# Gram products of a kNN kernel: one chunk of each batch as whole fp32 products, the parts of the points on VectorE, and weights' and relu's parts at other places

## The chip, the cores and the metric

The kernel runs on one core of a Trainium2 chip. The metric is the time of one execution on the device, in microseconds. Before the change the median of three runs is 366.45 us (366.42 to 366.62).

## What is computed

There are 4 batches. In each, `ctx_4096` gives 512 points with 1601 coordinates, and `x` gives 256 channels for each of the 512 points.

```
d2[n,m] = |p_n|^2 + |p_m|^2 - 2 p_n . p_m       gram of 512 x 512 over 1601 coordinates
idx     = top_k(-d2, 8)                         8 nearest points of each point, itself among them
twice, with the same four weights, for i in 0..3:
    p      = where(points >= 0, points, 0.01 * points)
    points = (Wc[i] p + sum over the 8 neighbours of Wn[i] p) / 9 + points
```

Centre and neighbour weights are the same matrix (`fside`), so a layer is: relu, one product with the weights, one product with the adjacency matrix (neighbours plus the point itself), and an addition to the state. Two calls with four blocks make 8 layers for each of 4 batches, 32 layer steps.

## The kernel before

**Accuracy by parts.** Values are fp32, while the products are done in fp32r, which keeps fewer bits. So each operand is taken apart: a high part (value times `LEAN`, rounded to fp32r), the rest (value minus high part), and from it a low part (rest times 64) and a mixed part (high minus 4096 times rest). High and low products go to the main sums in PSUM, mixed products to the mixed sums; `gram_and_diagonals` puts both together.

**The gram.** The 1601 coordinates of a batch are 12 tiles of 128 and a rest of 65. Two tiles are a pair (`k` = 0 to 5, 512 KB), two pairs are a chunk. Only ten of the sixteen 128 x 128 blocks are computed (`BLOCKS_OF`): per tile and per kind of part there are four products, two of 256 and two of 384 columns. A chunk is 16 products of each kind, 48 in all. Four raw slots hold pairs; a part's slot is freed by `chunk_used` (TensorE has done the mixed products of the chunk), the raw slot of a pair when its low and mixed parts are written. SyncE issues all loads, one after the other, and waits in that order (`load_pair`, L224).

**Who makes the parts.** ScalarE: high (L506) and low (L514). POOL: the rest (L275) of the pairs 0, 2, 4, 5 and of the rest unit. VectorE: the rest (L642) of pairs 1 and 3, and every mixed part (L651). Each engine runs its instructions in the written order.

**Order of a batch on TensorE** (L441): high, low and mixed products of chunk 0, 1, 2, then the rest unit (L348). Between them stand, for the batch before: `turn_neighbours`, `square_row` and `turn_distances`. The first product of a batch waits for `copy_main` of the batch before, with which ScalarE reads the main sums (L520). After the four grams come the layer steps.

**ScalarE in the grams** (L577): copy of the gram before, high parts, low parts, `copy_low`, and for the next batch its first two high parts, `neighbour_marks(b-1, 0)`, the low parts, `neighbour_marks(b-1, 1)`. Only then the next `copy_main`. The marks wait for VectorE's `neighbours` (L713, L715).

**A layer step s** takes batch b and layer l from `STEPS`, a list worked out at build time; a batch comes up again three or more steps later. TensorE: `y_step(s)` (high and low products of weights and relu parts, 16, L409 and L411; then 8 mixed products, L422), then `out_step(s-1)` (16 products with the adjacency matrix, L433). `y_step` waits for `y_rest` of the step before, since that reads the same main sums; the mixed products wait for `r_mixed(s)` and `y_lo(s-1)`. ScalarE: `relu_parts(s+1)` and then `y_high(s)` (L574). `relu_parts(n)` works in two halves of relu (L566) and high part (L569); each half waits for the state of the last step of that batch and for POOL's low part of part n-1, because there is one `relu` buffer. The parts have three buffers. POOL: `relu_low` (L287). VectorE: `split_y(s)` (y_rest L727, y_lo L731), first half of the state of step s-1 (L739), `relu_mixed(s+1)` (L665), second half.

```
            for s in range(B * LAYERS):
                if 2 <= s + 1 <= LAST_STEP:
                    relu_parts(s + 1)
                y_high(s)
```

Of the kernel before, what the change touches and what calls it, by code (L numbers as in the profile page):

```python
# [25 lines left out]
def knn_blocks_kernel(nc: bass.Bass, x: bass.AP, ctx_4096: bass.AP, fside: bass.AP, out: bass.AP):  # L26
    fp32 = mybir.dt.float32
# [28 lines left out]
    UNITS = PAIRS + 1  # L56
    LOW_ON_VECTOR = (1, 3)
# [8 lines left out]
    with es:  # L66
# [8 lines left out]
        raw, g_high, g_low, g_mixed = [], [], [], []  # L75
        with ExitStack() as points:
            for half in range(2):
                for name, parts, dt in (("raw", raw, fp32), ("g_high", g_high, fp32r), ("g_low", g_low, fp32r),
                                        ("g_mixed", g_mixed, fp32r)):
                    parts.append(points.enter_context(nc.sbuf_tensor(f"{name}_{half}", [P, 2, 2, N], dt)))  # L80
        r_low = sb("r_low", [P, 3, CH, N], fp32r)
# [60 lines left out]

        def out_at(s):
            return FIRST_WIDE if s < ENTER or s % 2 == 0 else SECOND_WIDE
# [10 lines left out]
        def lows_on_vector(b, k):  # L155

            return b * len(LOW_ON_VECTOR) + sum(1 for j in LOW_ON_VECTOR if j <= k)

        def lows_on_pool(b, k):
            return b * UNITS + k + 1 - lows_on_vector(b, k)  # L160

# [12 lines left out]
        pair_in = [sem(f"pair_in_{n}") for n in range(4)]  # L174
        rest_in = sem("rest_in")
# [6 lines left out]
        pool_rest_ready = sem("pool_rest_ready")  # L182
        dve_rest_ready = sem("dve_rest_ready")
        g_low_ready = sem("g_low_ready")
        g_mixed_ready = sem("g_mixed_ready")
        chunk_used = sem("chunk_used")
# [36 lines left out]
        def _(sp):  # L223
            def load_pair(b, k):  # L224
                before = b * PAIRS + k - 4
                if before >= 0:

                    done = before // PAIRS * UNITS + before % PAIRS + 1
                    sp.wait_ge(g_low_ready, done)
                    sp.wait_ge(g_mixed_ready, done)  # L230
                src = ctx_4096[b, 0:KT * P, :].rearrange("(p t) c -> p t c", t=KT)
                sp.dma_start(unit(b, k, raw, rest_raw), src[:, 2 * k:2 * k + 2, :]).then_inc(pair_in[slot_of(b, k)], 16)

            def load_rest(b):
                if b > 0:
                    sp.wait_ge(g_low_ready, b * UNITS)
                    sp.wait_ge(g_mixed_ready, b * UNITS)
# [32 lines left out]
        def _(pool):  # L270
            def points_rest(b, k):

                pool.wait_ge(g_high_ready, b * UNITS + k + 1)
                points = unit(b, k, raw, rest_raw)
                nc.gpsimd.tensor_tensor(points, points, unit(b, k, g_high, rest_high).bitcast(fp32), ALU.subtract)\  # L275
                    .then_inc(pool_rest_ready, 1)

            def chunk_rests(b, units):
                for k in units:
                    if k not in LOW_ON_VECTOR:  # L280
                        points_rest(b, k)

# [16 lines left out]
            chunk_rests(0, (0, 1))  # L299
            for b in range(B):  # L300
                chunk_rests(b, (2, 3))
                chunk_rests(b, (4, 5, 6))
                if b < B - 1:
                    chunk_rests(b + 1, (0, 1))
# [4 lines left out]
        def _(pe):  # L309
            def gram_tiles(b, k, stationary, moving, first, start, stop):  # L310

                for n, i in enumerate(ROWS):
                    if start and b > 0:
                        pe.wait_ge(main_copied if first == MAIN_BANK else gram_ready, (b - 1) * NB + FREED[n])
                    for t, tile in enumerate(stationary):
                        mm = nc.tensor.matmul(sums_of(i, first), tile[:, i * P:(i + 1) * P], row_of(i, moving[t]),  # L316
                                              start=(start and t == 0 and i < NB - 1), stop=stop)
# [498 lines left out]
```

## Time and profile before

| | |
|---|---|
| median of three runs | 366.45 us |
| the profiled execution's own time | 365.1 us |
| its span (first to last instruction) | 363.3 us |
| TensorE (PE) busy | 326.5 us, 90% |
| weight loads (PEld) | 297.4 us, 82% |
| VectorE (DVE) busy | 278.9 us, 77% |
| ScalarE (ACT) busy | 190.1 us, 52% |
| POOL busy | 133.1 us, 37% |
| loads of `raw` | 24 of 512 KB, landing after 4.4 us at the median |

The profile is one execution, so its times are held against its own span. In its rows L316 is line 316 of the kernel; `busy` is the time in which an engine executes, and the time behind a bracket or a bar is the idle time before an instruction with what ended it. Matmuls overlap each other: the distance between starts is the rate, not the duration of one.

### The profile page before, as it was taken

How to read it: one execution, taken by the hardware profiler on the slowest of the kernel's cores; microseconds unless marked ns; L12 is line 12 of the kernel's file. 1: busy time of each engine (PE TensorE's matmuls, PEld its weight loads, DVE VectorE, ACT ScalarE, POOL GpSimd, SP SyncE). 2: the span in 40 equal slices, each digit the busy share in tenths (PEclk: the TensorE clock that was granted, in tenths of full speed). 3: DMA queues.
4: the chain of work that ended last, by engine and by line, in shares of the span. 5: the costliest groups of instructions: out<-in, count | busy, mean ns of one | idle time of the engine just before them, and what ended most of it. 6: DMA issues, size and time to landing. Idle time of an engine off the chain costs nothing.

```text
span 363.3 us, 5144 instructions
## 1 busy us (share of the span) xinstructions
PE 326.5 (90%) x2024; PEld 297.4 (82%) x2024; DVE 278.9 (77%) x329; ACT 190.1 (52%) x273; POOL 133.1 (37%) x96
## 2 busy tenths in 40 slices
PE   3997797599399958799899999999999999999996
PEld 3996797599399947688788878898888888888984
DVE  2789989869895957488894786968868777959773
ACT  4678375574466456344745635536263646355410
POOL 5372272227026243142532432515152524425200
PEclk9999999699979969899999999999999999999999
DMA  6684062443320000000000000000000000000033
GB/s 246 195 287 168 7 200 87 132 163 127 100 88 2 0 0 3 0 1 2 1 2 0 2 0 2 0 2 1 0 2 0 2 0 3 0 2 0 0 117 115
DMA packets 7167, 18.68 MB, mean 51 GB/s; under 512 B 612, under 2 KB 1892, under 8 KB 7144
## 3 DMA queue, kind: packets, MB, share of 16 engines
q1 hardware_dynamic: 7144, 18.36, 15.1%
q8 instruction: 16, 0.26, 0.3%
q14 instruction: 7, 0.06, 0.1%
HBM read 16.26 MB, written 2.10 MB: 51 GB/s over the span
## 4 chain that ended last, share of the span: by engine, by line
PE 44%; DVE 6%; ACT 3%; issue 1%; DVEq 1%
PE wide L433 26%; PE wide L422 7%; PE wide L411 6%; PE wide L409 6%; DVE y_rest L727 2%; DVE y_lo L731 2%; DVE r_mixed L665 1%; DVE state L739 1%; ACT y_hi L574 1%; ACT relu L566 1%; DVEq L714 1%; ACT adj L542 0%; ACT r_high L569 0%; PE wide L395 0%; DVEq L730 0%
## 5 line engine op out<-in xcount | busy, mean ns | idle before, releaser
L287 POOL TENSOR_TENSOR r_low<-relu,r_high 128x512 fp32r<-128x512 f32 x64 | 83.4, 1318 | 140.1 <-ACT r_high L569 140.1
L433 PE MATMUL wide<-adj,y_hi 128*128 128x512 f32 (+1 forms) x260 | 101.8, 393 | 0.8 <-DVE state L739 0.8
L433 PE MATMUL wide<-adj,y_lo 128*128 128x512 f32 (+1 forms) x260 | 101.7, 392 | 0.0
L727 DVE TENSOR_TENSOR y_rest<-wide,y_hi 128x1024 f32<-128x1024 f32 x32 | 39.1, 1223 | 47.1 <-ACT y_hi L574 47.1
L409 PE MATMUL wide<-w_high,r_high 128*128 128x256 f32 x256 | 64.3, 289 | 1.5 <-DVE y_rest L727 1.5
L275 POOL TENSOR_TENSOR raw<-raw,g_high 128x1024 f32<-128x1024 f32 x16 | 38.5, 2417 | 68.9 <-ACT g_high L506 68.9
L411 PE MATMUL wide<-w_low,r_low 128*128 128x256 f32 x256 | 63.7, 286 | 0.0
L574 ACT CAST y_hi<-wide 128x1024 fp32r<-128x1024 f32 x32 | 32.3, 1008 | 58.8 <-PE wide L411 58.8
L566 ACT ACTIVATE relu<-state 128x512 f32<-128x512 f32 x64 | 40.2, 628 | 35.8 <-DVE state L739 30.0
L433 PEld LDWEIGHTS wide<-adj,y_hi 128*128 128x128 f32 x260 | 48.9, 188 | 11.4 <-DVE state L739 1.2
L433 PEld LDWEIGHTS wide<-adj,y_lo 128*128 128x128 f32 x260 | 49.0, 188 | 10.2
L316 PE MATMUL wide<-g_high 128*128 128x256 f32 (+1 forms) x192 | 35.9, 347 | 19.9 <-ACT gram L520 14.1
L409 PEld LDWEIGHTS wide<-w_high,r_high 128*128 128x128 f32 x256 | 49.8, 194 | 2.9 <-issue 1.7
L411 PEld LDWEIGHTS wide<-w_low,r_low 128*128 128x128 f32 x256 | 50.0, 195 | 1.2
L316 PEld LDWEIGHTS wide<-g_high 128*128 128x128 f32 x192 | 33.2, 221 | 20.8 <-issue 15.0
L651 DVE SCALAR_TENSOR_TENSOR g_mixed<-raw,g_high 128x1024 fp32r<-128x1024 f32 x24 | 41.4, 1765 | 11.1 <-POOL raw L275 11.1
L665 DVE SCALAR_TENSOR_TENSOR r_mixed<-r_low,r_high 128x1024 fp32r<-128x1024 f32 x32 | 48.4, 1513 | 0.0
L739 DVE SCALAR_TENSOR_TENSOR state<-wide,state 128x512 f32<-128x512 f32 (+1 forms) x65 | 43.7, 673 | 3.6 <-PE wide L433 3.5
L731 DVE SCALAR_TENSOR_TENSOR y_lo<-wide,y_rest 128x1024 fp32r<-128x1024 f32 x32 | 39.2, 1225 | 3.3
L569 ACT ACTIVATE r_high<-relu 128x512 fp32r<-128x512 f32 x64 | 40.5, 633 | 2.1
L422 PE MATMUL wide<-w_mixed,r_mixed 128*128 128x256 f32 x256 | 36.7, 285 | 2.8 <-DVE r_mixed L665 2.6
L422 PEld LDWEIGHTS wide<-w_mixed,r_mixed 128*128 128x128 f32 x256 | 32.4, 188 | 5.1 <-DVE r_mixed L665 5.0
(60 smaller groups left out, 347.7 us busy)
## 6 DMA issues: line engine op xcount, KB each, us to landing
raw<-in_ctx_dram SPq DMA_DIRECT2D x24, 512.0 KB, 4.4
state<-in_x_dram SPq DMA_DIRECT2D x4, 512.0 KB, 6.6
out_dram<-state SPq DMA_DIRECT2D x3, 512.0 KB, 2.8
w_raw<-in_fside_BxSxS_dram SPq DMA_DIRECT2D x1, 1024.0 KB, 9.5
rest_raw<-in_ctx_dram SPq DMA_DIRECT2D x4, 130.0 KB
out_dram<-state SPq DMA_DIRECT2D x1, 256.0 KB, 2.0
out_dram<-state SPq DMA_DIRECT2D x2, 128.0 KB, 1.7
```

The source lines that it names most:

```text
L287: nc.gpsimd.tensor_tensor(r_low[:, n % 3, h, :], relu[:, h, :], r_high[:, n % 3, h, :].bitcast(fp32), ALU.subtract).then_inc(r_low_ready, 1)
L316: mm = nc.tensor.matmul(sums_of(i, first), tile[:, i * P:(i + 1) * P], row_of(i, moving[t]), start=(start and t == 0 and i < NB - 1), stop ...
L409: nc.tensor.matmul(dst, r_high[:, s % 3, h, q * P:(q + 1) * P], w_high[:, w, h, :], start=(h == 0), stop=False)
L411: mm = nc.tensor.matmul(dst, r_low[:, s % 3, h, q * P:(q + 1) * P], w_low[:, w, h, :], start=False, stop=(h == CH - 1))
L422: mm = nc.tensor.matmul(dst, r_mixed[:, s % 3, h, q * P:(q + 1) * P], w_mixed[:, w, h, :], start=(h == 0), stop=(h == CH - 1))
L433: mm = nc.tensor.matmul(bank[to][:, cols], part[:, s % 2, q, h * P:(h + 1) * P], adj[:, b, q, cols], start=(q == 0 and part is y_hi), stop ...
L566: nc.scalar.activation(relu[:, h, :], state[:, b, h, :], ACT.Prelu, alpha=SLOPE)\
L651: nc.vector.scalar_tensor_tensor(unit(b, k, g_mixed, rest_mixed), unit(b, k, raw, rest_raw), -SHIFT, unit(b, k, g_high, rest_high).bitcast ...
L665: nc.vector.scalar_tensor_tensor(r_mixed[:, n % 3, :, :], r_low[:, n % 3, :, :].bitcast(fp32), -SHIFT, r_high[:, n % 3, :, :].bitcast(fp32 ...
L727: nc.vector.tensor_tensor(y_rest[:, :, :], wide[MAIN][:, :].rearrange("p (q o) -> p q o", q=NB), y_hi[:, s % 2, :, :].bitcast(fp32), ALU.s ...
L731: nc.vector.scalar_tensor_tensor(y_lo[:, s % 2, :, :], wide[MIXED][:, :].rearrange("p (q o) -> p q o", q=NB), UNMIX, y_rest[:, :, :], op0= ...
L739: nc.vector.scalar_tensor_tensor(state[:, b, h, cols], bank[at][:, cols], SHARE, state[:, b, h, cols], op0=ALU.mult, op1=ALU.add).then_inc ...
```

## The change

- The chunk `WHOLE_CHUNK[b]` of each batch (chunk 0 of batch 0, chunk 1 of the others) is not taken apart. ScalarE writes one scaled copy (-4096 times raw), and TensorE multiplies the scaled copy by raw itself, both fp32, into the mixed sums: 16 products instead of 48. The raw slots of such a chunk are free after its products. `scaled` lies where `g_mixed` lies.
- The first pair is loaded in two tiles with a semaphore of its own for each.
- The rest of every other pair, and of the rest unit, is computed on VectorE; POOL has only `relu_low` left besides the constants.
- The orders on TensorE, ScalarE and VectorE within the grams are written anew; `copy_main` stands ahead of `neighbour_marks(b-1, 1)`, `add_selves` behind the next gram, and `copy_adj(B-2)` and `turn_neighbours(B-2)` ahead of the layer steps. The low and mixed parts of the weights stand at other places.
- In the layer steps `relus_at(s)` names the relu parts that ScalarE and VectorE make in step s.

The diff, cut to its core (the waits of all parts count with `nth` instead of `UNITS`):

```diff
-    UNITS = PAIRS + 1
-    LOW_ON_VECTOR = (1, 3)
...
+    WHOLE_CHUNK = (0, 1, 1, 1)
...
             l, b = STEPS[s]
             return STEPS.index((l - 1, b))
+        def relus_at(s):
+            return [n for n in range(2, B * LAYERS)
+                    if s == max(n - 2 if STEPS[n][0] == 0 else step_before(n) + 2, n - 2)]
         def out_at(s):
             return FIRST_WIDE if s < ENTER or s % 2 == 0 else SECOND_WIDE
...
-        def lows_on_pool(b, k):
...
...
         def row_of(i, columns):
...
             def load_pair(b, k):
-                before = b * PAIRS + k - 4
-                if before >= 0:
-                    done = before // PAIRS * UNITS + before % PAIRS + 1
-                    sp.wait_ge(g_low_ready, done)
-                    sp.wait_ge(g_mixed_ready, done)
+                if b * PAIRS + k >= 4:
+                    old_b, old_k = divmod(b * PAIRS + k - 4, PAIRS)
+                    if is_whole(old_b, old_k):
+                        sp.wait_ge(chunk_used, old_b * 3 + old_k // 2 + 1)
+                    else:
+                        sp.wait_ge(g_low_ready, nth(old_b, old_k))
+                        sp.wait_ge(g_mixed_ready, nth(old_b, old_k))
                 src = ctx_4096[b, 0:KT * P, :].rearrange("(p t) c -> p t c", t=KT)
-                sp.dma_start(unit(b, k, raw, rest_raw), src[:, 2 * k:2 * k + 2, :]).then_inc(pair_in[slot_of(b, k)], 16)
+                if b == 0 and k == 0:
+                    for t in range(2):
+                        sp.dma_start(raw[0][:, 0, t, :], src[:, t, :]).then_inc(first_in[t], 16)
+                else:
+                    sp.dma_start(unit(b, k, raw, rest_raw), src[:, 2 * k:2 * k + 2, :])\
...
+            def whole_products(b, k):
+                pe.wait_ge(scaled_ready, 2 * (2 * b + k % 2) + 2)
+                mm = gram_tiles(b, tiles_of(b, k, scaled, rest_raw), tiles_of(b, k, raw, rest_raw), MIXED_BANK,
+                                start=(k == 0))
+                if k % 2 == 1:
+                    mm.then_inc(chunk_used, 1)
+            def first_products():
+                for t in range(2):
+                    pe.wait_ge(scaled_ready, t + 1)
+                    for i in ROWS:
+                        nc.tensor.matmul(sums_of(i, MIXED_BANK), scaled[0][:, 0, t, i * P:(i + 1) * P],
+                                         row_of(i, raw[0][:, 0, t, :]), start=(t == 0 and i < NB - 1), stop=False)
...
-            for b in range(B):
+            first_products()
+            whole_products(0, 1)
+            high_products(0, 1)
+            low_products(0, 1)
+            mixed_products(0, 1)
+            pe.wait_ge(consts_ready, 2 + NB)
+            pe.wait_ge(w_in, 16)
+            turn_weights(0)
+            turn_weights(1)
+            high_products(0, 2)
+            low_products(0, 2)
+            turn_weights(2)
+            turn_weights(3)
+            mixed_products(0, 2)
+            rest_products(0)
+            for b in range(1, B):
                 high_products(b, 0)
+                low_products(b, 0)
                 if b >= 2:
                     turn_neighbours(b - 2)
-                low_products(b, 0)
-                if b >= 1:
-                    square_row(b - 1)
                 mixed_products(b, 0)
-                high_products(b, 1)
-                if b >= 1:
-                    turn_distances(b - 1)
-                low_products(b, 1)
-                mixed_products(b, 1)
-                if b == 0:
-                    pe.wait_ge(consts_ready, 2 + NB)
-                    pe.wait_ge(w_in, 16)
-                    turn_weights(0)
-                    turn_weights(1)
+                square_row(b - 1)
+                whole_products(b, 2)
+                turn_distances(b - 1)
+                whole_products(b, 3)
                 high_products(b, 2)
                 low_products(b, 2)
                 mixed_products(b, 2)
-                if b == 0:
-                    turn_weights(2)
...
+                n = b * PAIRS + k
+                act.wait_ge(pair_in[n % 4], 16 * (n // 4 + (1 if n % 4 else 0)))
+                if n >= 4:
+                    act.wait_ge(chunk_used, n // 2 - 1)
+            def scale_points(b, k):
+                if b == 0 and k == 0:
+                    for t in range(2):
+                        act.wait_ge(first_in[t], 16)
+                        nc.scalar.mul(scaled[0][:, 0, t, :], raw[0][:, 0, t, :], -SHIFT).then_inc(scaled_ready, 1)
+                else:
+                    wait_pair(b, k)
+                    nc.scalar.mul(unit(b, k, scaled, rest_raw), unit(b, k, raw, rest_raw), -SHIFT)\
+                        .then_inc(scaled_ready, 2)
             def points_high(b, k):
...
+            points_high(0, 3)
+            points_low(0, 2)
+            points_low(0, 3)
             for b in range(B):
-                if b > 0:
-                    copy_main(b - 1)
-                points_high(b, 2)
-                points_high(b, 3)
-                if b >= 2:
-                    copy_adj(b - 2)
-                points_low(b, 2)
-                points_low(b, 3)
                 for k in (4, 5, 6):
...
                     copy_low(b - 1)
                 for k in (4, 5, 6):
                     points_low(b, k)
+                if b == 1:
+                    for l in range(BLOCKS):
+                        act.wait_ge(w_rest_ready, l + 1)
+                        nc.scalar.mul(w_low[:, l, :, :], w_raw[:, l, :, :], SHIFT).then_inc(w_ready, 1)
                 if b == 0:
                     weights_high(0)
...
-                else:
+                if b == 0:
                     weights_high(2)
                     weights_high(3)
-                    for l in range(BLOCKS):
-                        act.wait_ge(w_rest_ready, l + 1)
-                        nc.scalar.mul(w_low[:, l, :, :], w_raw[:, l, :, :], SHIFT).then_inc(w_ready, 1)
-            copy_main(B - 1)
+                if b == B - 1:
+                    relu_parts(0)
+                    neighbour_marks(b - 1, 1)
+                    relu_parts(1)
+                copy_main(b)
+                if b < B - 1:
+                    if b > 0:
+                        neighbour_marks(b - 1, 1)
+                    scale_points(b + 1, 2)
+                    scale_points(b + 1, 3)
+                if b > 0:
+                    copy_adj(b - 1)
             for s in range(B * LAYERS):
-                if 2 <= s + 1 <= LAST_STEP:
-                    relu_parts(s + 1)
+                for n in relus_at(s):
+                    relu_parts(n)
...
             def chunk_parts(b, units):
                 for k in units:
-                    if k in LOW_ON_VECTOR:
-                        points_rest(b, k)
+                    points_rest(b, k)
                 for k in units:
                     points_mixed(b, k)
...
-            chunk_parts(0, (0, 1))
+            chunk_parts(0, (2, 3))
             dve.wait_ge(consts_ready, 2 + NB)
             for b in range(B):
-                if b > 0:
-                    gram_and_diagonals(b - 1)
-                chunk_parts(b, (2, 3))
-                if b > 0:
-                    distances(b - 1)
                 chunk_parts(b, (4, 5))
-                if b > 0:
-                    neighbours(b - 1, 0)
                 chunk_parts(b, (6,))
-                if b > 0:
-                    neighbours(b - 1, 1)
                 if b == 0:
                     weights(0)
                     weights(1)
-                else:
-                    neighbours(b - 1, 2)
-                if b < B - 1:
-                    chunk_parts(b + 1, (0, 1))
-                if b == 0:
+                    chunk_parts(1, (0, 1))
                     weights(2)
                     weights(3)
-                    for l in range(BLOCKS):
-                        weights_mixed(l)
+                    weights_mixed(0)
+                    weights_mixed(1)
                 else:
+                    neighbours(b - 1, 0)
+                    if b == 1:
+                        weights_mixed(2)
+                        weights_mixed(3)
+                    neighbours(b - 1, 1)
+                    if b < B - 1:
+                        chunk_parts(b + 1, (0, 1))
+                    neighbours(b - 1, 2)
                     neighbours(b - 1, 3)
+                    if b == B - 1:
+                        add_selves(b - 1)
+                        relu_mixed(0)
+                        relu_mixed(1)
+                gram_and_diagonals(b)
+                if 0 < b < B - 1:
                     add_selves(b - 1)
-            relu_mixed(0)
-            gram_and_diagonals(B - 1)
+                split_diagonal(b)
+                if b < B - 1:
+                    distances(b)
             for s in range(B * LAYERS):
                 split_y(s)
                 if s > 0:
                     update(s - 1, 0, ALL, 2 * out_at(s - 1), 0)
-                if s + 1 <= LAST_STEP:
-                    relu_mixed(s + 1)
+                for n in relus_at(s):
+                    relu_mixed(n)
                 if s > 0:
                     update(s - 1, 1, ALL, 2 * out_at(s - 1) + 1, 1)
```

## Rows read from the trace of the kernel before

**Rows 1.** The page: span, and busy tenths of TensorE in 40 slices.

```profile
span 363.3 us, 5144 instructions
...
PE   3997797599399958799899999999999999999996
```

**Rows 2.** Windows cut at first products: time, busy (count) by engine, clock, DMA share, GB/s.

```profile
35.00:67.50 32.50, 24.48 (x164) 23.72 (x164) 29.26 (x43) 17.47 (x25) 11.81 (x5) 0.95 0.39 122
67.50:100.20 32.70, 26.86 (x181) 26.32 (x181) 27.85 (x41) 19.29 (x27) 11.90 (x5) 0.92 0.36 121
100.20:133.60 33.40, 29.11 (x197) 28.38 (x197) 24.61 (x42) 20.50 (x32) 14.49 (x8) 0.86 0.07 22
...
222.60:356.00 133.40, 133.22 (x801) 117.09 (x799) 102.93 (x101) 64.65 (x96) 48.75 (x38) 1.00 0.02 9
```

**Rows 3.** Waits of TensorE: releaser, us in total, times, longest.

```profile
PE wide L316 <- ACT gram L520: 14.1, 3, 5.8
...
PE wide L395 <- DVE nbr L720: 4.3, 1, 4.3
```

**Rows 4.** Timeline of TensorE, first 25 us: start, us, instruction, count.

```profile
5.79 4.33 PE L316 MATMUL wide<-g_high 128*128 128x256 f32 x16 [5.79 <-ACT g_high L506]
...
14.68 2.51 PE L316 MATMUL wide<-g_high 128*128 128x256 f32 x16
17.02 2.51 PE L316 MATMUL wide<-g_low 128*128 128x256 f32 x16
...
21.72 1.04 PE L360 MATMUL wide<-ident,w_raw 128*128 128x128 f32 x8
22.51 2.62 PE L316 MATMUL wide<-g_high 128*128 128x256 f32 x16
```

**Rows 5.** Groups of instructions up to 190 us: busy and mean ns, idle before.

```profile
L316 PEld LDWEIGHTS wide<-g_low 128*128 128x128 f32 x192 | 28.1, 188 | 0.0
...
L651 DVE SCALAR_TENSOR_TENSOR g_mixed<-raw,g_high 128x1024 fp32r<-128x1024 f32 x24 | 41.4, 1765 | 11.1 <-POOL raw L275 11.1
```

**Rows 6.** The tile raw up to 70 us: duration ns min/median/max, first and last start.

```profile
L651 DVE SCALAR_TENSOR_TENSOR g_mixed<-raw,g_high x14: 1210/1216/3418, 9.2 to 63.1; 128x1024 fp32r<-128x1024 f32 x14
L275 POOL TENSOR_TENSOR raw<-raw,g_high x10: 2380/2407/2502, 5.8 to 69.2; 128x1024 f32<-128x1024 f32 x10
L642 DVE TENSOR_TENSOR raw<-raw,g_high x5: 1214/2266/2579, 7.0 to 60.9; 128x1024 f32<-128x1024 f32 x5
...
DMA to landing us min/median/max: 3.3/4.6/7.0
```

**Rows 7.** Timeline of SyncE: DMA issues from 10 us on.

```profile
10.51 1.45 SPq L232 DMA_DIRECT2D raw<-in_ctx_dram  x2
```

**Rows 8.** The page's DMA issues: KB each, median us to landing.

```profile
w_raw<-in_fside_BxSxS_dram SPq DMA_DIRECT2D x1, 1024.0 KB, 9.5
```

**Rows 9.** Timeline of TensorE: first products of steps 12 and 13.

```profile
222.48 0.28 PE L409 MATMUL wide<-w_high,r_high 128*128 128x256 f32 x1
...
229.07 0.28 PE L409 MATMUL wide<-w_high,r_high 128*128 128x256 f32 x1
```

**Rows 10.** Timeline of ScalarE in step 12.

```profile
222.29 0.63 ACT L566 ACTIVATE relu<-state 128x512 f32<-128x512 f32 x1 [3.27 <-DVE state L739]
...
225.18 1.00 ACT L574 CAST y_hi<-wide 128x1024 fp32r<-128x1024 f32 x1
```

**Rows 11.** Timeline of VectorE in step 12.

```profile
226.21 1.23 DVE L727 TENSOR_TENSOR y_rest<-wide,y_hi 128x1024 f32<-128x1024 f32 x1 [2.27 <-ACT y_hi L574]
...
229.28 1.81 DVE L665 SCALAR_TENSOR_TENSOR r_mixed<-r_low,r_high 128x1024 fp32r<-128x1024 f32 x1
```

**Rows 12.** Timeline of POOL in step 12.

```profile
225.35 1.30 POOL L287 TENSOR_TENSOR r_low<-relu,r_high 128x512 fp32r<-128x512 f32 x1 [0.38 <-ACT r_high L569]
```

**Rows 13.** Chain that ended last: mixed products of steps 13 and 16.

```profile
231.14 1.22 PE wide L422 x8
...
251.16 1.21 PE wide L422 x8
```

More of the change, by code:

```diff
@@ L71, in sem @@
             return es.enter_context(nc.semaphore(name))
-        raw, g_high, g_low, g_mixed = [], [], [], []
+        raw, g_high, g_low, g_mixed, scaled = [], [], [], [], []
         with ExitStack() as points:
             for half in range(2):
-                for name, parts, dt in (("raw", raw, fp32), ("g_high", g_high, fp32r), ("g_low", g_low, fp32r),
-                                        ("g_mixed", g_mixed, fp32r)):
+                for name, parts, dt in (("raw", raw, fp32), ("g_high", g_high, fp32r), ("g_low", g_low, fp32r)):
                     parts.append(points.enter_context(nc.sbuf_tensor(f"{name}_{half}", [P, 2, 2, N], dt)))
+                with nc.sbuf_tensor(f"g_mixed_{half}", [P, 2, 2, N], fp32r) as part:
+                    g_mixed.append(part)
+                scaled.append(points.enter_context(nc.sbuf_tensor(f"scaled_{half}", [P, 2, 2, N], fp32)))
         r_low = sb("r_low", [P, 3, CH, N], fp32r)
@@ L153, in tiles_of, with is_whole, nth @@
             return [unit(b, k, pairs, rest)[:, t, :] for t in range(2)]
-        def lows_on_vector(b, k):
-            return b * len(LOW_ON_VECTOR) + sum(1 for j in LOW_ON_VECTOR if j <= k)
-        def lows_on_pool(b, k):
-            return b * UNITS + k + 1 - lows_on_vector(b, k)
+        def is_whole(b, k):
+            return k // 2 == WHOLE_CHUNK[b]
+        def nth(b, k):
+            return b * (PAIRS - 1) + sum(1 for j in range(k + 1) if not is_whole(b, j))
         def row_of(i, columns):
@@ L174, in knn_blocks_kernel @@
         pair_in = [sem(f"pair_in_{n}") for n in range(4)]
+        first_in = [sem(f"first_in_{t}") for t in range(2)]
         rest_in = sem("rest_in")
@@ L270, in _ @@
         def _(pool):
[L271 to L280, printed above, removed]
-                        points_rest(b, k)
             def relu_low(n):
@@ L309, in _, with gram_tiles @@
         def _(pe):
-            def gram_tiles(b, k, stationary, moving, first, start, stop):
+            def gram_tiles(b, stationary, moving, first, start):
                 for n, i in enumerate(ROWS):
@@ L314, in gram_tiles @@
                         pe.wait_ge(main_copied if first == MAIN_BANK else gram_ready, (b - 1) * NB + FREED[n])
[L315 to L317 removed]
+                    for t in range(2):
+                        mm = nc.tensor.matmul(sums_of(i, first), stationary[t][:, i * P:(i + 1) * P],
+                                              row_of(i, moving[t]), start=(start and t == 0 and i < NB - 1), stop=False)
                 return mm
```

80 lines of the change are left out of this document (29 added, 51 removed).

## Prediction

> **What bounds the kernel now.** I read the busy slices first. TensorE is at 9 tenths in every slice from the seventeenth on and has its holes before that [rows 1], and the granted clock dips there too, to 0.86 in one part [rows 2]. Cut at the first product of each batch, the first part holds one gram after the other: batches 1 and 2 take 32.5 and 32.7 us each, with 24.5 and 26.9 us of TensorE busy, and 33.4 us pass from batch 3's first product to the first layer step [rows 2]. The waits say what ends these holes: 14.1 us in three waits for ScalarE's copy of the previous gram (`copy_main`), which stands behind the neighbour marks, and 4.3 us for the neighbours of batch 2, ahead of the first step [rows 3]. From 222.6 us to 356 us TensorE is busy for 133.2 of 133.4 us [rows 2]: the 32 layer steps are bound by TensorE. A microsecond saved in the first part arrives at the end; a microsecond by which another engine comes late in a layer step does too.
>
> **Price of a whole product.** 16 fp32r products of one chunk pass in 17.02 - 14.68 = 2.34 us, 0.146 us each [rows 4], so a chunk as high, low and mixed costs 48 of them, 7.0 us. The new form has 16 products of fp32 by fp32; no such product is in the trace. From below: as cheap as an fp32r product, 2.3 us a chunk. The nearest fp32 rows, transposes of 128 columns, pass in (22.51 - 21.72) / 8 = 0.099 us [rows 4]; 320 / 128 of it is 0.247 us a product, 4.0 us a chunk. From above: four streams, each with a weight load of 0.188 us [rows 5] in the open, 4 x (0.146 + 0.188) = 1.34 us a product. The transposes only move values. The kernel needs two parts of each operand to carry a value, so an engine that takes both operands apart has 2 x 2 products to stream. I take 4 x 0.146 = 0.585 us, 9.35 us a chunk: 2.3 us more than now, for each batch, on TensorE. The Trainium skill, FP8 and Floating Point Precision, TensorE Precision Notes, states that true FP32 is four passes through the array. By it the sum is the one below; by the transposes alone it would be the second rival.
>
> **VectorE and POOL.** A subtraction of a pair costs POOL 2.41 us and VectorE 1.21 us at best, up to 2.58 us beside POOL; a mixed part costs 1.22 us, up to 3.42 us beside POOL [rows 6]. With POOL out of the first part and two pairs fewer, VectorE has for the points 4 x 1.2 + 4 x 1.2 + 1.4 (the rest unit) = 11 us a batch. Now it is busy for 27.9 us in batch 2 [rows 2], 41.4 / 4 = 10.3 us of it in mixed parts of pairs [rows 5] and some 5 us in two subtractions and the rest unit; that leaves about 13 us of other work (neighbours, diagonals, distances). 24 us hide behind a TensorE batch of about 29 us. ScalarE makes 2 scalings instead of 4 parts, 2 us less of 17.5 us.
>
> **Batch 0.** The first tile (half a pair) lands before 4 us, its scaling takes 0.55 us (half a high part), and TensorE starts near 4.2 us instead of 5.8 [rows 4]. The first 16 products took 4.3 us instead of 2.5 [rows 4]; I keep that loss as 1.7 us. Chunk 0 is used up at 4.2 + 1.7 + 9.4 = 15.5 us, and only then may SyncE issue pair (0,4): raw itself is the operand, so its slot is free after the products, where it is free after the parts now (10.5 us [rows 7]). Queued behind it are pair (0,5), the weights and pairs (1,0), (1,1). The weights land 9.5 us after their issue [rows 8]: 17.0 + 9.5 = 26.5 us. TensorE is through chunk 1 at 22.6 us and waits for w_in about 4 us, with some 1.7 us of half clock after it. Batch 1 starts near 39.5 us (35.0 now): 4.5 us lost.
>
> **Batches 1 to 3.** TensorE per batch: two chunks of 7.0, one of 9.35, the rest units 1.75, rows and transposes about 2, in all 27.2 us. The next batch's first pair follows the whole chunk (its slot again): use ends 8.8 us before the batch's end, then landing 4.6 us at the median [rows 6], two high parts 2.1, a subtraction 1.2, a low part 1.1: 9 us, after which `copy_main` follows. So its wait is some 0.8 us instead of 5.8. The order of VectorE now puts the last neighbours and the gram before `add_selves`: `turn_neighbours` waits about 2.5 us in batches 2 and 3. Starts: batch 2 at 66.7 us (67.5 now), batch 3 at 97.3 (100.2), first layer step at 128.4 (133.6), because the neighbours of batch 2 are there (about 123 us) and the 4.3 us wait and its cold clock go. `copy_adj` and relu(2) now stand ahead of y_high(0), which costs 1 us; the wait for the distances of batch 3 stays. Step 2 starts at 146.1 us (150.9 now): the first part gains 4.8 us.
>
> **The layer steps.** The code moves relu parts: part n was issued at step n - 1, now at max(step_before(n) + 2, n - 2). From step 9 on that gives two parts at steps 9, 12, 15, ..., 27, one at the next step, none at the third (worked out from STEPS). On ScalarE they stand ahead of y_high(s). I set T = 0 at the start of y_step(12), 222.48 us [rows 9]. A step is 16 products of 256 columns (1.9 us), 8 more (0.9) and 16 of 512 (3.7), at 0.146 / 320 us a column. Now y_high(12) starts at 2.7, right behind relu(13) [rows 10]; VectorE follows with y_rest, y_lo, state and r_mixed(13) [rows 11]. TensorE starts step 13 at 6.6 [rows 9], and for this y_rest(12) must have read the main sums. With relu(14) ahead as well:
> - relu(14) is four instructions (0.6 us each, 2.5 us), and its two halves wait for POOL's r_low(13), 1.3 us a half [rows 12], because `relu` has one buffer. r_high of part 13 starts at 2.0, r_low ends at 4.05, relu(14) ends and y_high(12) starts at 5.3.
> - y_rest starts 1.03 us behind y_high and takes 1.23 [rows 10, 11]: step 13 starts at 7.7, not 6.6. Stall 1.1 us.
> - r_mixed(13) starts 229.28 - 226.21 = 3.07 us behind y_rest [rows 11] and takes 1.22 us without POOL: 5.3 + 1.03 + 3.07 + 1.2 = 10.6. The mixed products could start at 7.7 + 1.9 = 9.6. Stall 1.05 us.
> - r_mixed(14) stands before the state's second half, which ends at 12.4; relu(15), ahead of y_high(13), needs it (1.2 us): y_high(13) at 13.6, step 14 at 16.0, where TensorE is through at 10.7 + 0.9 + 3.7 = 15.3. Stall 0.7 us.
> - Step 14 has no relu ahead and runs freely: step 15 at 22.6.
>
> Now three steps take 251.16 - 231.14 = 20.0 us [rows 13], of which 0.2 to 0.3 is a late r_mixed (its 1.81 us, stretched by POOL [rows 11]). The new three take 22.6: 2.6 us more. From step 12 to step 30 there are six such rounds, 15.7 us. The rounds around steps 5 to 11, followed in the same way, add 3.0 us: y_high(5) 2.7 us later, then relu(8) and relu(9) one step early. The steps lose 18.7 us, and cover on TensorE there is none.
>
> The Trainium skill, SBUF — State Buffer, Who interferes with whom, says that a VectorE instruction with two SBUF inputs and a GpSimd one that reads SBUF lock each other out for a whole instruction. The 1.81 us beside 1.22 agrees; by the page alone the new order, which pulls POOL's work away from r_mixed, would win the 0.27 us a round, 2 us in all.
>
> **The sum.** 363.3 - 4.8 + 18.7 = 377.2 us of span; 365.1 - 363.3 = 1.8 us lie around it, 379.0 us. The median of the runs, 366.45, stands 1.35 us above the profiled one: 380.4, say 380 us.
>
> **Rivals.**
> - *The relu parts are absorbed* (the other side). If y_high(12) still starts before 4.2, y_rest is out before 6.6 and no step stalls; from there on each us costs about two. For it: ScalarE is idle for 3.3 us ahead of the relu [rows 10], and r_mixed escapes POOL. Against: the two waits for r_low and the order on the engine leave 5.3. Then 366.45 - 4.8 - 2 = 360 us.
> - *Whole products at the price of the transposes*, 0.247 us: TensorE's batch shrinks to 22 us, VectorE's 24 us and its waits become the bound, the first part gains some 12 us more: 368 us; with 0.146 us about 366.
> - *Whole products dearer than four streams*, weight loads in the open: at 0.7 us each 64 x 0.115 = 7 us, 388 us; at the upper end, 1.34 us, 64 x 0.755 = 48 us, 428 us. Against: in this trace weight loads of 0.188 us stand beside products 0.146 us apart [rows 4, 5], so they are covered.
> - *Slot waits bite harder*: the pairs loaded after a whole chunk land in up to 7.0 us instead of 4.6 [rows 6], in three batches: 2.4 x 3 = 7 us, 387 us.
>
> **Chances.** Forecast 0.65; relu absorbed 0.09; cheap products 0.10; dear products 0.08; late slots 0.08. The forecast's own range is 373 to 386 us (±1 us in each round's start, ±3 us in batch 0). With the neighbours, 368 to 389 us hold eight in ten. Below 0.2% (0.7 us) a measurement does not tell a change from none. Faster gets the absorbed case and a quarter of the cheap one, 0.12; same 0.03; slower 0.85.
>
> **What would show it.** TensorE's first product near 4.2 us; a hole of about 4 us before the weights' transposes; the L316 waits for the gram below 1.5 us each; whole products 0.585 us apart; y_step(0) near 128 us; y_high about 5.3 us behind the start of steps 12, 15, 18, and three steps in 22.6 us. If three steps still take 20 us, the forecast is wrong by 19 us and the kernel is faster; if whole products come at 0.25 us, it is wrong by about 12.

## The result and the profile after

The changed kernel takes 375.85 us (median of 4 runs, 375.62 to 377.02) against 366.44 us for the kernel before, run beside it: a ratio of 1.0265 (95% interval 1.0241 to 1.0289), 9.4 us slower. The forecast was 380 us.

The page of the changed kernel: span, and busy tenths and clock of TensorE in 40 slices.

```profile
span 373.8 us, 4989 instructions
...
PE   5989999898899479996998998979989898997996
...
PEclk9999999999999788999999999999999999999999
```

Set beside [rows 1], the first third is fuller, and the second half, all nines before but for its last slice, now has an eight or a seven every few slices. The windows of the changed kernel say how much (time, busy and count of PE, PEld, DVE, ACT, POOL, clock, DMA share, GB/s), cut at the first products of batches 1, 2, 3, of step 0 and at steps 2, 12 and 30:

```profile
0.00:35.15 35.15, 29.50 (x156) 25.43 (x157) 17.89 (x19) 19.69 (x25) 2.29 (x12) 1.00 0.60 207
35.15:61.60 26.45, 25.78 (x149) 22.76 (x149) 21.43 (x39) 16.18 (x26) 0.00 (x0) 1.00 0.36 134
61.60:90.80 29.20, 26.96 (x164) 23.67 (x165) 22.07 (x43) 17.05 (x25) 0.00 (x0) 1.00 0.37 131
90.80:120.00 29.20, 27.87 (x181) 24.59 (x181) 21.98 (x46) 19.61 (x32) 5.22 (x4) 1.00 0.18 59
120.00:141.40 21.40, 14.10 (x72) 12.55 (x73) 15.29 (x26) 5.80 (x9) 2.94 (x3) 0.81 0.00 0
141.40:216.80 75.40, 69.86 (x418) 60.41 (x417) 53.89 (x62) 38.88 (x59) 27.02 (x20) 0.99 0.00 1
216.80:353.00 136.20, 123.29 (x722) 104.75 (x720) 84.35 (x89) 63.84 (x94) 52.78 (x38) 1.00 0.00 1
```

Batch 1 takes 26.5 us where [rows 2] had 32.5, batches 2 and 3 take 29.2 us each instead of 32.7 and 33.4, all at full clock. In the last window TensorE is busy for 123.3 of 136.2 us; the same 18 steps took 120.1 us before, and were all busy. The starts of some steps, from TensorE's timeline, in us:

| | before | after | difference of the stretch |
|---|---|---|---|
| step 0 | 133.6 | 120.0 | -13.6 |
| step 2 | 150.9 | 141.4 | +4.1 |
| step 12 | 222.5 | 216.8 | +3.8 |
| step 30 | 342.6 | 353.0 | +16.1 |
| end of the span | 363.3 | 373.8 | +0.1 |

TensorE's waits in the changed kernel (releaser, us in total, times, longest):

```profile
PE wide L423 <- DVE y_rest L753: 13.8, 17, 3.3
PE wide L436 <- DVE r_mixed L688: 7.0, 8, 1.2
PE wide L353 <- ACT scaled L523: 4.3, 1, 4.3
PE wide L394 <- DVE dist L730: 2.6, 1, 2.6
PE wide L409 <- DVE nbr L746: 2.6, 2, 1.3
PE wide L314 <- ACT gram L548: 1.7, 2, 1.0
...
PE wide L374 <- DMA w_raw<-in_fside_BxSxS_dram: 1.4, 1, 1.4
```

The 14.1 us for the copied gram [rows 3] are 1.7 now; y_rest, 1.5 us in one wait before, is the longest wait, in 17 of the 32 steps.

**One round of three steps.** The timeline of TensorE at the starts of steps 21 and 22 and the mixed products of 22, then of ScalarE in step 21 and at y_high(22), of POOL, and of VectorE (start, us, instruction, idle before and its end):

```profile
284.87 0.28 PE L423 MATMUL wide<-w_high,r_high 128*128 128x256 f32 x1
...
292.44 0.35 PE L423 MATMUL wide<-w_high,r_high 128*128 128x256 f32 x1 [0.81 <-DVE y_rest L753]
...
295.41 0.86 PE L436 MATMUL wide<-w_mixed,r_mixed 128*128 128x256 f32 x5 [0.82 <-DVE r_mixed L688]
```

```profile
286.68 0.63 ACT L597 ACTIVATE r_high<-relu 128x512 fp32r<-128x512 f32 x1
287.61 0.63 ACT L594 ACTIVATE relu<-state 128x512 f32<-128x512 f32 x1 [0.30 <-POOL r_low L291]
288.28 0.63 ACT L597 ACTIVATE r_high<-relu 128x512 fp32r<-128x512 f32 x1
288.84 0.63 ACT L594 ACTIVATE relu<-state 128x512 f32<-128x512 f32 x1
289.50 0.64 ACT L597 ACTIVATE r_high<-relu 128x512 fp32r<-128x512 f32 x1
290.04 1.00 ACT L602 CAST y_hi<-wide 128x1024 fp32r<-128x1024 f32 x1
...
298.33 1.00 ACT L602 CAST y_hi<-wide 128x1024 fp32r<-128x1024 f32 x1
```

```profile
286.21 2.54 POOL L291 TENSOR_TENSOR r_low<-relu,r_high 128x512 fp32r<-128x512 f32 x2 [8.96 <-ACT r_high L597]
```

```profile
291.07 1.23 DVE L753 TENSOR_TENSOR y_rest<-wide,y_hi 128x1024 f32<-128x1024 f32 x1 [5.31 <-ACT y_hi L602]
...
294.14 2.35 DVE L688 SCALAR_TENSOR_TENSOR r_mixed<-r_low,r_high 128x1024 fp32r<-128x1024 f32 x2
296.41 0.68 DVE L765 SCALAR_TENSOR_TENSOR state<-wide,state 128x512 f32<-128x512 f32 x1
```

Step 21 starts at 284.87. ScalarE has part 22 in r_high by 287.3, waits 0.30 us for POOL's r_low, makes part 23 and copies y_high at 290.04, 5.2 us after the step's start; before it was 2.7 [rows 9, 10]. y_rest ends at 292.30, and step 22 begins at 292.44, 7.57 us after step 21. Two r_mixed in a row end the first part's at 295.3: the mixed products start at 295.41, 2.97 us behind the step's start instead of 1.9. The state's second half ends at 297.1, y_high(22) comes at 298.33, and step 23 begins after 8.29 us. Step 24 follows after 6.69. Three steps: 22.55 us, where [rows 13] give 20.0.

### The profile page after: what moved, and what is told of

It is laid out like the page before. It is cut to its first block and busy times, and to the rows that moved or that the text cites. A ratio compares the mean times of both kernels' runs of the same rounds, so it can differ in the third digit from the quotient of the medians.

```text
span 373.8 us, 4989 instructions
## 1 busy us (share of the span) xinstructions
PE 334.8 (90%) x1960; PEld 289.2 (77%) x1960; DVE 249.3 (67%) x333; ACT 183.1 (49%) x266; POOL 90.3 (24%) x76
## 5 line engine op out<-in xcount | busy, mean ns | idle before, releaser
L291 POOL TENSOR_TENSOR r_low<-relu,r_high 128x512 fp32r<-128x512 f32 x64 | 88.0, 1387 | 261.0 <-ACT r_high L597 261.0
L423 PE MATMUL wide<-w_high,r_high 128*128 128x256 f32 x256 | 66.1, 295 | 13.8 <-DVE y_rest L753 13.8
L436 PEld LDWEIGHTS wide<-w_mixed,r_mixed 128*128 128x128 f32 x256 | 33.2, 193 | 10.6 <-DVE r_mixed L688 9.0
L688 DVE SCALAR_TENSOR_TENSOR r_mixed<-r_low,r_high 128x1024 fp32r<-128x1024 f32 x32 | 38.3, 1217 | 2.4 <-POOL r_low L291 2.4
L669 DVE TENSOR_TENSOR raw<-raw,g_high 128x1024 f32<-128x1024 f32 x16 | 19.2, 1221 | 22.6 <-ACT g_high L537 22.4
L314 PE MATMUL wide<-raw,scaled 128*128 128x256 f32 (+1 forms) x112 | 31.3, 432 | 0.0
L537 ACT ACTIVATE g_high<-raw 128x1024 fp32r<-128x1024 f32 x16 | 16.5, 1056 | 22.5 <-DMA raw<-in_ctx_dram 15.8
L314 PEld LDWEIGHTS wide<-raw,scaled 128*128 128x128 f32 x112 | 21.0, 190 | 7.6
```

The lines of the kernel that those rows point to most:

```text
L291: nc.gpsimd.tensor_tensor(r_low[:, n % 3, h, :], relu[:, h, :], r_high[:, n % 3, h, :].bitcast(fp32), ALU.subtract).then_inc(r_low_ready, 1)
L314: mm = nc.tensor.matmul(sums_of(i, first), stationary[t][:, i * P:(i + 1) * P], row_of(i, moving[t]), start=(start and t == 0 and i < NB - ...
L423: nc.tensor.matmul(dst, r_high[:, s % 3, h, q * P:(q + 1) * P], w_high[:, w, h, :], start=(h == 0), stop=False)
L436: mm = nc.tensor.matmul(dst, r_mixed[:, s % 3, h, q * P:(q + 1) * P], w_mixed[:, w, h, :], start=(h == 0), stop=(h == CH - 1))
L688: nc.vector.scalar_tensor_tensor(r_mixed[:, n % 3, :, :], r_low[:, n % 3, :, :].bitcast(fp32), -SHIFT, r_high[:, n % 3, :, :].bitcast(fp32 ...
```

## The experiments

All were run beside the kernel before (365.9 to 366.25 us in those sets). Line numbers differ by a few between the kernels.

**1. `e1_old_relus`: the old places of relu's parts in the changed kernel.**

```diff
         def relus_at(s):
-            return [n for n in range(2, B * LAYERS)
-                    if s == max(n - 2 if STEPS[n][0] == 0 else step_before(n) + 2, n - 2)]
+            return [s + 1] if 2 <= s + 1 <= LAST_STEP else []
```

> The changed kernel, with relus_at(s) giving part s + 1 alone as before, on ScalarE and VectorE. Theory A (ScalarE: a second relu part ahead of y_high(s) makes y_rest, and so the next step, late): the steps fall back to 6.67 us, minus 16 us from step 12 on and minus 4 us in steps 2 to 12, 1 to 2 us more since relu(2) leaves the place ahead of y_high(0): 354 to 357 us, that is 9 to 12 us below the kernel before. Rival B (VectorE's order with two r_mixed in a row is the cause) gives the same here. Rival C (the loss is whole products or the new gram orders, and steps are only shifted): above 370 us.

Measured: 356.07 us, ratio 0.9728 (0.968 to 0.9776). Steps 12 to 30 take 120.1 us, as before. This one function is 19.8 us of the changed kernel's time; rival C is out. ScalarE's timeline in step 19 shows the old order, y_high between two parts:

```profile
274.26 0.63 ACT L596 ACTIVATE r_high<-relu 128x512 fp32r<-128x512 f32 x1
274.80 1.00 ACT L601 CAST y_hi<-wide 128x1024 fp32r<-128x1024 f32 x1
275.70 0.63 ACT L593 ACTIVATE relu<-state 128x512 f32<-128x512 f32 x1
```

**2. `e2_before_new_relus`: the new places in the kernel before.**

```diff
-                if 2 <= s + 1 <= LAST_STEP:
-                    relu_parts(s + 1)
+                for n in relus_at(s):
+                    relu_parts(n)
...
-                if s + 1 <= LAST_STEP:
-                    relu_mixed(s + 1)
+                for n in ([1] if s == 0 else []) + relus_at(s):
+                    relu_mixed(n)
```

> The kernel before, with relus_at(s) alone taken from the change (part 1's mixed part stays in step 0). Theory A and rival B: plus 16 us from step 12 on and plus 4 us before it, 384 to 388 us. Rival C: within 2 us of 366.4.

Measured: 386.03 us, ratio 1.0542 (1.0498 to 1.0586), 20.1 us over before. Its waits are the changed kernel's:

```profile
PE wide L321 <- ACT gram L525: 13.9, 3, 5.8
PE wide L414 <- DVE y_rest L732: 12.4, 17, 1.9
PE wide L427 <- DVE r_mixed L670: 7.0, 10, 0.8
```

The cost is the same in either kernel, so it doesn't depend on the grams.

**3 and 4. ScalarE's and VectorE's order, one old and one new.** In `e3_scalar_old_order` only the call of `relu_parts` goes back to part s + 1, in `e4_vector_old_order` only that of `relu_mixed`:

```diff
-                for n in relus_at(s):
-                    relu_parts(n)
+                if 2 <= s + 1 <= LAST_STEP:
+                    relu_parts(s + 1)
```

```diff
-                for n in relus_at(s):
-                    relu_mixed(n)
+                if 2 <= s + 1 <= LAST_STEP:
+                    relu_mixed(s + 1)
```

> The changed kernel with ScalarE's relu parts in the old order (part s + 1 in step s) and VectorE's mixed parts in the new one. Theory A: nothing stands ahead of y_high but the part that stood there; VectorE now waits in r_mixed for parts that come later, which holds the state's second half and the next y_rest back by 0.5 us in one step of three: 356 to 361 us. Rival B: about 375 us, as with both orders new.

> The changed kernel with VectorE's mixed parts in the old order and ScalarE's relu parts in the new one. Theory A: of the three stalls of a round (1.1, 1.05, 0.7 us) the last goes, as the state's second half no longer stands behind r_mixed of the second part; two remain: about 1.9 us a round over before, 368 to 373 us. Rival B: 355 to 357 us.

Measured: 360.86 us, 0.9861 (0.9816 to 0.9906), and 372.39 us, 1.0176 (1.0126 to 1.0225). Theory A holds for the cause: with ScalarE's old order the kernel is 15.0 us faster than the changed one, with VectorE's 3.5 us. Its third stall is only half right. The waits of experiment 4:

```profile
PE wide L436 <- DVE r_mixed L688: 10.0, 18, 1.2
PE wide L423 <- DVE y_rest L753: 9.6, 9, 3.3
```

The wait for y_rest is gone from one step of three (9 waits instead of 17), but the mixed products wait for r_mixed more often (18 instead of 8). A round from step 21 on takes 22.2 us, not 22.55 and not the 21.9 that were expected. Experiment 3 also holds two surprises. From step 9 on all steps take 6.57 us, less than the kernel before: r_mixed of every third part no longer comes late. And steps 8 to 9 take 13.3 us instead of 6.7. VectorE shows why (start, us, idle before):

```profile
186.05 0.68 DVE L765 SCALAR_TENSOR_TENSOR state<-wide,state 128x512 f32<-128x512 f32 x1
193.62 1.23 DVE L688 SCALAR_TENSOR_TENSOR r_mixed<-r_low,r_high 128x1024 fp32r<-128x1024 f32 x1 [6.89 <-POOL r_low L291]
194.76 0.68 DVE L765 SCALAR_TENSOR_TENSOR state<-wide,state 128x512 f32<-128x512 f32 x1
```

In step 7 it waits for part 9, which ScalarE makes only behind y_high(7) and the copy of batch 3's adjacency matrix; the second half of a state stands behind, and the next output step waits for that: TensorE is idle for 4.3 us, and its clock is 0.50 in the 4.4 us that follow. I had put 0.5 us on this wait in one step of three; in the later rounds it costs nothing, and here it costs 6.6 us once.

**5. `e5_copy_main_ahead`: the kernel before with the copy's new place.**

```diff
-                if b > 0:
-                    copy_main(b - 1)
+                if b == 1:
+                    copy_main(0)
...
                 if b > 0:
+                    if b < B - 1:
+                        copy_main(b)
                     neighbour_marks(b - 1, 1)
```

> The kernel before, with one edit of ScalarE's order: copy_main(b) stands ahead of neighbour_marks(b-1, 1). Theory D (the copy's place alone held TensorE): the waits for the gram of 5.8 us in batches 2 and 3 shrink to about 1, with 1.7 us of half clock each: 9 to 12 us, 354 to 357 us. Rival E (VectorE's order holds the rest of the chain, since its gram still stands behind neighbours and add_selves, so square_row comes at nearly the same time): 1 to 2 us a batch, 362 to 365 us.

Measured: 362.85 us, 0.9887 (0.9851 to 0.9922). Theory D fell, rival E holds: the wait for the gram falls from 14.1 to 6.4 us, and the next products wait for VectorE's diagonals instead:

```profile
PE wide L316 <- ACT gram L520: 6.4, 3, 2.2
...
PE wide L372 <- DVE diag_lo L699: 4.2, 2, 2.1
```

**6. `e6_rests_on_vector`: the kernel before with every rest on VectorE.**

```diff
-    LOW_ON_VECTOR = (1, 3)
+    LOW_ON_VECTOR = tuple(range(7))
```

> The kernel before, with every rest on VectorE (LOW_ON_VECTOR names all seven units), nothing else. Theory F: VectorE gets 4 x 1.2 us and 0.7 us more a batch and loses about 4 us of stretched parts and 2.8 us of waits for POOL, so it is as long as before and ScalarE's low parts come about 1 us earlier: 362 to 367 us. Rival G (the port and POOL's 2.4 us were the first part's bound): below 360 us. Rival H (VectorE overloaded): above 369 us.

Measured: 356.14 us, 0.9697 (0.9661 to 0.9734): theory F fell, rival G holds, 10.1 us. The groups of VectorE up to 130 us (busy, mean ns):

```profile
L642 DVE TENSOR_TENSOR raw<-raw,g_high 128x1024 f32<-128x1024 f32 x24 | 28.4, 1221 | 10.6 <-ACT g_high L506 10.4
L651 DVE SCALAR_TENSOR_TENSOR g_mixed<-raw,g_high 128x1024 fp32r<-128x1024 f32 x24 | 28.3, 1221 | 0.0
```

The mixed parts fall from 41.4 us and 11.1 us of waits [rows 5] to 28.3 and none. VectorE computes 16 pairs more in 15 us (13.4 us for 8 before, 28.4 for 24) and gets nearly all of it back: 13.1 us in the mixed parts alone. TensorE's wait for the copied gram falls from 14.1 to 7.4 us, and that for the neighbours from 4.3 to 1.5. How much of this is POOL's slower subtraction (2.41 against 1.22 us) and how much the stretched parts, no run separates.

**7. `e7_no_whole_chunk`: experiment 1 without whole chunks.** All pairs in parts; the loads, waits and counts are adapted, and the first pair is loaded in one piece again.

```diff
-    WHOLE_CHUNK = (0, 1, 1, 1)
+    WHOLE_CHUNK = (-1, -1, -1, -1)
...
-                whole_products(b, 2)
+                high_products(b, 1)
                 turn_distances(b - 1)
-                whole_products(b, 3)
+                low_products(b, 1)
+                mixed_products(b, 1)
...
-                    scale_points(b + 1, 2)
-                    scale_points(b + 1, 3)
+                    points_high(b + 1, 2)
+                    points_high(b + 1, 3)
```

> Experiment 1's kernel (changed orders, old relus) without whole chunks: all 12 tiles of a batch as high, low and mixed parts on VectorE and ScalarE. TensorE has 1.3 to 1.5 us a batch less (48 fp32r products, 7.05 us, for 16 fp32 ones, 8.5 us), VectorE 4.9 us more and ScalarE 2.1 us more. Theory I (whole chunks pay by relieving VectorE, whose 22 us a batch become 27 and meet TensorE's 26): 357 to 363 us, slower than 356.1. Rival J (TensorE is the bound and VectorE's time is hidden): 350 to 353 us.

Measured: 350.94 us, 0.9563 (0.9521 to 0.9605). Theory I fell and rival J holds: whole chunks, with the split first load, cost 5.1 us (3.8 us between the two profiled executions). In its windows of batches 1 to 3 VectorE is busy for 24 to 27.5 us, and TensorE for 99, 91 and 89% of the time:

```profile
33.40:57.80 24.40, 24.23 (x165) 23.70 (x165) 24.04 (x39) 18.73 (x28) 0.00 (x0) 1.00 0.37 117
57.80:85.90 28.10, 25.46 (x183) 24.61 (x182) 27.53 (x49) 19.43 (x27) 0.00 (x0) 1.00 0.46 145
85.90:115.50 29.60, 26.43 (x198) 25.35 (x197) 25.41 (x47) 21.55 (x34) 5.20 (x4) 1.00 0.16 51
```

An engine busy for 98% of a window (VectorE in batch 2) need not be late in all that it does. It is late in part: TensorE's waits for the distances are 5.2 us here and 2.7 in experiment 1. Its first products also start later, at 6.0 us instead of 4.3.

**8. `e8_whole_as_fp32r`: experiment 1 with cheap whole products.**

```diff
-                scaled.append(points.enter_context(nc.sbuf_tensor(f"scaled_{half}", [P, 2, 2, N], fp32)))
+                scaled.append(points.enter_context(nc.sbuf_tensor(f"scaled_{half}", [P, 2, 2, N], fp32r)))
...
-                mm = gram_tiles(b, tiles_of(b, k, scaled, rest_raw), tiles_of(b, k, raw, rest_raw), MIXED_BANK,
+                mm = gram_tiles(b, tiles_of(b, k, scaled, rest_raw), tiles_of(b, k, scaled, rest_raw), MIXED_BANK,
```

(The same exchange of operand in `first_products`.) Both operands are the scaled copy now, in fp32r: this kernel leaves out the exact products and does not compute the gram, so its time alone is of use.

> Experiment 1's kernel with the whole chunks' products as fp32r instead of fp32: scaled is written in fp32r and is both operands, so the gram isn't the reference's; loads, semaphores and orders stay. A whole chunk costs 16 x 0.146 = 2.3 us instead of 8.5. Theory K (the fp32 streams are on TensorE's path until VectorE's 22 us a batch bind): 4 to 5 us a batch, 336 to 344 us. Rival L (the price of whole products lies beside other waits): 352 to 356 us.

Measured: 342.64 us, 0.9337 (0.9299 to 0.9375), 13.4 us below experiment 1: theory K. A whole chunk goes from 16 x 0.54 = 8.6 us to 16 x 0.146 = 2.3 us on TensorE, 25 us in all, of which 13.4 arrive. The waits show the rest, now on the other engines:

```profile
PE wide L393 <- DVE dist L729: 5.2, 4, 2.6
PE wide L313 <- ACT gram L547: 4.9, 2, 3.1
...
PE wide L408 <- DVE nbr L745: 3.6, 3, 3.0
```

So the second rival of the prediction had the kernel with cheap products about right: it put 14 us on products of 0.146 us (366 instead of 380).

**9. `e9_first_steps`: experiment 7 with two moves on VectorE.**

```diff
                         relu_mixed(0)
-                        relu_mixed(1)
...
             for s in range(B * LAYERS):
+                if s == 1:
+                    distances(B - 1)
                 split_y(s)
+                if s == 0:
+                    relu_mixed(1)
```

(`distances(B - 1)` leaves the end of step 1.)

> Experiment 7's kernel (new gram orders, old relus, no whole chunk) with two moves on VectorE: the mixed part of relu 1 goes back into step 0, behind split_y(0), so that the last gram no longer waits for POOL (2.4 us); and distances(B-1) goes from the end of step 1 to its start, so that turn_distances no longer waits behind the state of step 0 (2.7 us). Theory M (both waits of TensorE, 4.3 us for y_rest and 2.7 us for the distances, are VectorE's order alone, each with about 1.5 us of half clock behind it): 342 to 346 us. Rival N (something else is as late, the copy of the last gram or the state of step 0): 348 to 351 us.

Measured: 343.68 us, 0.939 (0.936 to 0.9421): theory M, 7.3 us. Step 0 to 1 takes 5.3 us instead of 9.0, step 1 to 2 takes 9.2 instead of 12.2.

**10. `e10_mixed_early`: experiment 9 with what experiment 3 showed.**

```diff
-                for n in relus_at(s):
+                for n in mixed_at(s):
                     relu_mixed(n)
...
+        def mixed_at(s):
+            return [n for n in range(2, B * LAYERS)
+                    if s == (n - 1 if n < 10 else max(step_before(n) + 2, n - 2))]
```

> Experiment 9's kernel with VectorE's mixed parts from part 10 on at max(step_before + 2, n - 2), ScalarE's relu parts as before the change. In experiment 3 this order had steps of 6.57 us without the late r_mixed (0.27 us in one step of three). Expected: 2 us below experiment 9 (7 times 0.27). Rival: the steps around 9 give it back, as in experiment 3, where step 8 to 9 took 13.3 us: equal or slower.

Measured: 342.87 us, 0.936 (0.933 to 0.9389). Steps 12 to 30 take 118.4 us instead of 120.0 in experiment 9, so the late r_mixed is gone as expected. The medians are only 0.8 us apart and the intervals of the two experiments overlap: a gain in time is likely, not shown. It beats the kernel before by 23 us and the changed one by 33.

**11. `e11_before_two_edits`: experiments 5 and 6 together.** The kernel before with:

```diff
-    LOW_ON_VECTOR = (1, 3)
+    LOW_ON_VECTOR = tuple(range(7))
...
-                if b > 0:
-                    copy_main(b - 1)
+                if b == 1:
+                    copy_main(0)
...
+                    if b < B - 1:
+                        copy_main(b)
```

> The kernel before, with both edits of experiments 5 and 6: every rest on VectorE, and copy_main(b) ahead of neighbour_marks(b-1, 1). Theory O (the two take away different waits: 7.4 us for the copy are still in experiment 6): 349 to 353 us, near experiment 7, so that rests and the copy's place are the whole gain of the first part. Rival P (VectorE's order, with the gram behind the neighbours, holds it): 354 to 356 us.

Measured: 351.57 us, 0.9604 (0.9576 to 0.9633), theory O: 14.5 us, a little more than 3.4 and 10.1. It is within 0.7 us of experiment 7. But the two kernels get there in different ways: experiment 7 starts step 0 at 115.5 us and this one at 120.4, while steps 0 and 1 take 21.1 us there and 17.4 here. So the other new orders gain another 4.9 us ahead of the steps and lose 3.7 of them in the first two, which experiment 9 gets back.

## Why the prediction was right, point by point

- **Direction and cause of the slowdown: right, shown** by experiments 1 to 4. The round was forecast at 22.6 us and takes 22.55; y_high at 5.3 us behind the step's start comes at 5.2; the stalls of 1.1, 1.05 and 0.7 us are 1.0, 1.1 and 0.7. Steps 12 to 30 lose 16.1 us (15.7 forecast), steps 2 to 12 3.8 (3.0). VectorE's part in it, the third stall, is less clean than the forecast had it (experiment 4).
- **Cover on TensorE: none, right.** The stalls arrive at the end whole.
- **Price of a whole product: right in kind.** It is recorded as two matmuls. Eight take 47.00 - 42.69 = 4.31 us in the changed kernel:

```profile
42.69 4.47 PE L314 MATMUL wide<-raw,scaled 128*128 128x256 f32 x16
47.00 0.60 PE L394 MATMUL wide<-ident,dist 128*128 128x128 f32 x4
```

  0.54 us each, 3.7 fp32r products instead of the 4 I took. The Trainium skill states four passes (FP8 and Floating Point Precision, TensorE Precision Notes); the trace agrees to within 8%, and why a pass is a little shorter than an fp32r product of 0.146 us is open. The price of the transposes, 0.247 us, was not it.
- **The first part's gain: mis-sized.** 4.8 us up to step 2 were forecast, 9.5 measured. The 4.7 us between them, less the 1.3 us by which the steps lose more than forecast, make the span 373.8 instead of 377.2 us; the last 1.1 us are the distance from the profiled span to the median, 2.05 us and not 3.15. In batch 0 TensorE waits 1.4 us for the weights, not 4, and keeps its clock: they landed 7.4 us after their issue (which came at 17.01, as forecast), not 9.5, and batch 1 starts at 35.15 us, not 39.5. That the issue came on time was luck: the first eight products took 7.4 us (4.27 to 11.65), 3.1 us more than eight take later, where 1.7 us had been put on the start, and the lower price of a product gave part of it back; the forecast's own sum for it, 4.2 + 1.7 + 9.4, is 15.3 and not 15.5. Each whole chunk is 0.7 us cheaper, and `turn_neighbours` waits 1.3 us a batch, not 2.5. Step 0 starts at 120.0, not 128.4.
- **Steps 0 to 2: mis-sized the other way.** 21.4 us, not 17.7. The last gram stands on VectorE behind r_mixed(1), which waits 2.42 us for POOL; y_rest(0) makes TensorE wait 3.3 us, and the start of step 1 runs at half clock:

```profile
129.00:133.00 4.00, 4.00 (x21) 4.00 (x20) 1.48 (x3) 1.01 (x1) 0.00 (x0) 0.50 0.00 0
```

  I had priced only ScalarE's order there, at 1 us, and put nothing on r_mixed(1) ahead of the gram. Experiment 9 moves it back, together with the distances, and steps 0 and 1 take 14.5 us.
- **VectorE and POOL: I never gave this edit a gain of its own.** I counted VectorE's load as hidden, and missed that POOL's slower subtractions and the stretched parts stood on the path. Before experiment 6 I still expected 0 to 4 us; it is 10.1 in the kernel before. A mixed part takes 1765 ns on average beside POOL and 1221 without. The Trainium skill (SBUF — State Buffer, Who interferes with whom) states that a VectorE instruction with two SBUF inputs contends with a GpSimd instruction that reads SBUF; the trace agrees.
- **Whole chunks relieve VectorE: true, and worth less than they cost.** They free 4.9 us of VectorE a batch, of which TensorE's waits for the distances show 2.5 us in the whole kernel, and cost TensorE 8.6 - 7.0 = 1.6 a batch, 6.4 in all; experiments 1 and 7 differ by 5.1 us.
- **Slots freed only by products: hidden as forecast**, 1.7 us of waits for the copied gram in the whole part, though the loads landed after 5.5 us at the median instead of 4.4.
- **A misreading without weight:** TensorE's slices before are all nines from the twenty-first on [rows 1], not from the seventeenth.

The change thus is a gain of 10 us up to step 2 and a loss of 20 us behind it. Of the first, the rests and the copy's place give 14.5 us, the whole chunks take 5.1 away, and the other orders give 4.9 us ahead of step 0 and lose 3.7 in steps 0 and 1.

## What to carry to other kernels

Work that is issued early on an in-order engine is not early for free: ask what stands behind it, and by how much the follower may slip before the next engine waits (here 1.5 us of slack, and 2.5 us put ahead of it). Put early work behind the instruction that the bottleneck waits for. Moving work onto a fuller engine can be a gain when it takes a slower engine out of the chain and the other instructions of the fuller one are no longer stretched beside it (here from 1765 to 1221 ns).

## What the hardware showed beyond that

- An fp32 product of 128 x 128 by 256 or 384 columns is recorded as two matmuls with one weight load each and takes 0.54 us on average, with the loads covered.
- TensorE's clock fell to 0.81 over the 21.4 us of steps 0 and 1, and was 0.50 (the level of 1.2 GHz) from 129 to 133 us, right behind a wait of 3.3 us; in the layer steps from 12 on, with two or three waits of about 1 us in every 22.6, it stayed at 1.00. The length of the last wait does not settle it: in experiment 11 the clock was 0.59 from 35.4 to 39.6 us, right behind a wait of 1.65 us, and in the kernel before it was 1.00 from 35.0 to 37.5 us, right behind one of 2.50 us.
